# Graph kernel on one core: message biases and candidate kept in PSUM banks, step 2 placed anew

**Profiler page.** How to read it: one execution, slowest core, us unless ns; L and a number is a source line. 1 busy time by engine, 2 the same in 40 slices (tenths; PEclk the granted TensorE clock), 3 DMA queues, 4 the chain that set the end, 5 groups by cost and what they waited for, 6 DMA issues and landing times. The chain is left out here.

```text
span 3197.8 us, 64188 instructions
## 1 busy us (share of the span) xinstructions
PE 2930.7 (92%) x15190; PEld 2190.1 (68%) x15190; DVE 2733.8 (85%) x6069; ACT 2323.9 (73%) x4363; POOL 2322.0 (73%) x2606
## 2 busy tenths in 40 slices
PE   4999999999999999999979999799999688888886
PEld 3777777777777777777657777577777466666664
DVE  5999898989898989989869999699999577777775
ACT  3888888888888888888757777577777355555554
POOL 5777777777777777777677777467664477777775
PEclk9999999999999999999989999899999899999998
DMA  3444454545444344434345555456555344443332
GB/s 70 126 125 124 124 131 115 141 112 135 120 126 129 118 128 124 127 120 135 112 114 155 159 155 156 135 144 170 168 165 158 103 119 118 118 118 109 119 114 73
DMA packets 366639, 408.51 MB, mean 128 GB/s; under 512 B 55067, under 2 KB 237889, under 8 KB 366422
## 3 DMA queue, kind: packets, MB, share of 16 engines
q1 hardware_dynamic: 316374, 332.96, 33.6%
q0 software_dynamic: 50176, 74.63, 11.9%
HBM read 216.99 MB, written 193.15 MB: 128 GB/s over the span
## 5 line engine op out<-in xcount | busy, mean ns | idle before, releaser
L1188 POOL DMA_INDIRECT g<-table,at_all x588 | 723.5, 1230 | 315.8 <-issue 162.0
L125 PE MATMUL bank<-h,wt 128*128 128x512 f32 x882 | 414.0, 596 | 0.0
L1363 DVE COPY_PREDICATED msg<-mask,kept 128x512 f32<-128x512 uint8 x441 | 324.6, 736 | 57.7 <-ACT msg L1258 41.3
L1258 ACT ACTIVATE kept<-bank,bs 128x512 f32<-128x512 f32 x441 | 286.4, 687 | 14.4 <-PE bank L133 10.6
L503 POOL DMA_INDIRECT where<-rows_all,last_all x196 | 213.0, 1087 | 106.5 <-issue 84.7
L703 DVE SCALAR_TENSOR_TENSOR bank<-bank,bs,r 128x512 f32<-128x512 f32 x294 | 219.4, 746 | 81.8 <-ACT r L559 81.8
L1205 POOL DMA_INDIRECT out_rows<-for,last_all x196 | 219.8, 1122 | 77.8 <-issue 62.7
L125 PE MATMUL bank<-x1T,wt 128*128 128x512 f32 x588 | 270.4, 596 | 0.7 <-ACT x1T L554 0.7
L497 POOL DMA_INDIRECT xd<-x_rows,dst_all x196 | 215.0, 1097 | 70.7 <-issue 70.7
L160 PE MATMUL bank<-wt,h 128*128 128x128 f32 x1568 | 254.6, 275 | 0.0
L131 PE MATMUL bank<-g_hi,w_hi 128*128 128x512 f32 x588 | 241.9, 411 | 11.2 <-DVE g_lo L1351 8.8
(11 more groups left out here) (157 smaller groups left out, 9219.5 us busy)
## 6 DMA issues: line engine op xcount, KB each, us to landing
table<-hr SPq DMA_DIRECT2D x196, 256.0 KB, 3.5
h<-state SPq DMA_DIRECT2D x147, 256.0 KB
mask<-mask_d SPq DMA_DIRECT2D x147, 192.0 KB
xr<-x_rows SPq DMA_DIRECT2D x98, 256.0 KB, 3.0
table<-x1r SPq DMA_DIRECT2D x98, 256.0 KB, 4.7
out_rows<-or SPq DMA_DIRECT2D x98, 256.0 KB, 3.0
state<-new_h SPq DMA_DIRECT2D x98, 256.0 KB
table<-hrow SPq DMA_DIRECT2D x98, 256.0 KB
```

What stands on the lines that cost most here:

```text
L125: return nc.tensor.matmul(o, w(name, rows), operand, start=first, stop=last)
L1188: nc.gpsimd.indirect_dma_start(out=g[u][:, c, :], out_offset=None, in_=tables[s][:, :], in_offset=bass.IndirectOffsetOnAxis(ap=column(at_a ...
L1258: nc.scalar.activation(to[:, :], spare(f"t{kind}", t)[:, :], ACT.Identity, bias=b(f"et{kind}")).then_inc(e_ready, 1)
L1363: nc.vector.copy_predicated(msg[t.par][:, :], mask[t.par][:, kind - 1, :], kept[kind - 1][:, :]).then_inc(laid, 1)
```

**Old kernel.**

- median of three runs: 3247.1 us
- the profiled execution, its time: 3199.92 us
- its span in the profile: 3197.8 us
- mean granted clock of TensorE: 0.982 of full speed
- busy over the span: PE / DVE / ACT / POOL: 92% / 85% / 73% / 73%

**Reference program.**

```
x = layernorm(x + gnn0(x, edges))              # difference features, segment max, MLP
h = x
for _ in range(3):                             # STEPS
    t = einsum('nd,kod->kno', h, W_et) + b_et  # one product per edge type, 4 types
    a = segment_sum(t[etypes, src], dst)
    r = sigmoid(a @ Wir + h @ Whr + b);  z = sigmoid(a @ Wiz + h @ Whz + b)
    n = tanh(a @ Win + b_in + r * (h @ Whn + b_hn))
    h = (1 - z) * n + z * h
out = layernorm(x + sigmoid([h, x] @ i_w.T + i_b) * (h @ j_w.T + j_b))
```

**Patch.** In all three steps the message of type 1, 2 or 3 gets its bias in place in its bank, and VectorE lays it from that bank; the SBUF tiles `kept` and `n_` are gone, and the sum, the tanh and the product of the candidate stay in the candidate's bank. So banks come free after `laid` and `h_ready`, no longer after `e_ready` and `t2_ready`. In steps 0 and 1 type 0 comes first, the split of `h` on ScalarE ahead of the update gate, and the gathers of a tile are divided two and two between two rounds (they were three and one). In step 2 the final products and the gate trail by one round, VectorE's order is new, GpSimd scatters tile `o` (two before the current one) and does the power between its third and fourth scatter instead of after the first gather. The diff, whole:

```diff
@@ -999,8 +999,7 @@
             g, h, same, mask = (two(n, s_, d) for n, s_, d in (
                 ("g", rows, F32), ("h", cols, F32), ("same", cols, BF16), ("mask", [P, KT - 1, TILE], U8)))
             g_hi, g_lo, a_hi, a_lo, h_hi, h_lo = (two(n, cols, F32R) for n in ("g_hi", "g_lo", "a_hi", "a_lo", "eh_hi", "eh_lo"))
-            msg, a, r_, z_, t1_, n_, new_h = (two(n, cols) for n in ("msg", "a", "er_", "ez_", "et1_", "en_", "new_h"))
-            kept = [sbo(f"kept{k}", cols) for k in range(1, KT)]
+            msg, a, r_, z_, t1_, new_h = (two(n, cols) for n in ("msg", "a", "er_", "ez_", "et1_", "new_h"))
             zh_ = sbo("ezh_", cols)
             hrow, x1r, x1T, gate_, yo_, or_ = (two(n, s_) for n, s_ in (
                 ("hrow", rows), ("fx1r", rows), ("fx1T", cols), ("fgate", rows), ("fyo", rows), ("for_", rows)))
@@ -1050,12 +1049,13 @@
 
             def every_round(body):
 
-                for k in range(-2, ET + 1):
-                    body(*stages(0, k))
-
-
-            MESSAGE_OF_STEP = [[1, 0, 2, 3], [1, 0, 2, 3]]
-            EVICT_OF_STEP = [[1, 0, 2, 3], [1, 0, 2, 3]]
+                for k in range(-2, ET + 2):
+                    i = Tile(0, k)
+                    body(*[t if t.exists() else None for t in (i + (-2), i + (-1), i, i + 1, i + 2)])
+
+
+            MESSAGE_OF_STEP = [[0, 1, 2, 3], [1, 0, 2, 3]]
+            EVICT_OF_STEP = [[0, 1, 2, 3], [1, 0, 2, 3]]
             SPLIT_H = [True, True, False]
 
             for s in range(STEPS):
@@ -1072,22 +1072,22 @@
                 SPARE_OF_STEP = [
                     [
                         ("g", 1, (g_lo_ready, 1, n0, 0)),
-                        ("t1", 1, (e_ready, KT, n0, 0)),
-                        ("t0", 1, (e_ready, KT, n0, 1)),
-                        ("t2", 1, (e_ready, KT, n0, 2)),
-                        ("t3", 1, (e_ready, KT, n0, 3)),
+                        ("t0", 1, (e_ready, KT, n0, 0)),
+                        ("t1", 1, (laid, 3, n0, 0)),
+                        ("t2", 1, (laid, 3, n0, 1)),
+                        ("t3", 1, (laid, 3, n0, 2)),
                         ("rows", -1, (hrow_ready, 1, n0, 0)),
                     ],
                     [
                         ("g", 1, (g_lo_ready, 1, n0, 0)),
                         ("hn", 0, (t1_ready, 1, n0, 0)),
-                        ("in", 0, (t2_ready, 1, n0, 0)),
-                        ("t1", 1, (e_ready, KT, n0, 0)),
+                        ("i", -1, (gate_ready, 1, 0, 0)),
+                        ("j", -1, (yo_ready, 1, 0, 0)),
+                        ("t1", 1, (laid, 3, n0, 0)),
                         ("t0", 1, (e_ready, KT, n0, 1)),
-                        ("t2", 1, (e_ready, KT, n0, 2)),
-                        ("t3", 1, (e_ready, KT, n0, 3)),
-                        ("i", 0, (gate_ready, 1, 0, 0)),
-                        ("j", 0, (yo_ready, 1, 0, 0)),
+                        ("in", 0, (h_ready, 1, n0, 0)),
+                        ("t2", 1, (laid, 3, n0, 1)),
+                        ("t3", 1, (laid, 3, n0, 2)),
                     ],
                 ]
                 SPARE = SPARE_OF_STEP[1 if final else 0]
@@ -1156,15 +1156,15 @@
                                 sp.dma_start(edge_rows(tables[s + 1], t.n), hrow[t.par][:, :, :]).then_inc(h_stored[t.par], 16)
 
                         def edge_round(p, i, n, a):
+                            store_state(p)
+                            store_rows(p)
                             load_aux(a)
                             load_h(a)
-                            store_state(i)
-                            store_rows(p)
 
                         def last_round(p, i, n, a):
-                            load_x1(i)
-                            load_h(a)
-                            load_aux(a)
+                            load_aux(n)
+                            load_h(i)
+                            load_x1(p)
 
                         rounds(sp, last_round if final else edge_round)
                         if not final:
@@ -1213,24 +1213,24 @@
                                 freed(pool, f_ready, t.n - 1)
                                 nc.gpsimd.tensor_tensor(rs_[t.par][:, :], ve_[:, :], minus_half[:, :], ALU.pow).then_inc(rs_ready, 1)
 
-                        def edge_round(p, i, n, a):
-                            gather(n, 3, first=False)
+                        def edge_round(o, p, i, n, a):
+                            gather(n, 0, first=False)
+                            gather(n, 2, first=False)
                             find(a, 2)
+                            gather(a, 3, first=True)
+                            find(a, 3)
+                            gather(a, 1, first=False)
+
+                        def last_round(o, p, i, n, a):
                             gather(a, 2, first=True)
-                            find(a, 3)
                             gather(a, 0, first=False)
                             gather(a, 1, first=False)
-
-                        def last_round(p, i, n, a):
-                            gather(a, 3, first=True)
+                            gather(a, 3, first=False)
+                            scatter(o, 2, first=True)
+                            scatter(o, 0, first=False)
+                            scatter(o, 3, first=False)
                             rstd(p)
-                            gather(a, 0, first=False)
-                            gather(a, 2, first=False)
-                            gather(a, 1, first=False)
-                            scatter(p, 1, first=True)
-                            scatter(p, 0, first=False)
-                            scatter(p, 3, first=False)
-                            scatter(p, 2, first=False)
+                            scatter(o, 1, first=False)
 
                         every_round(last_round if final else edge_round)
                         if final:
@@ -1248,15 +1248,14 @@
                         def evict(t, kind):
                             if t is not None:
                                 act.wait_ge(t_full, KT * (n0 + t.n) + message_place[kind] + 1)
+                                bank = spare(f"t{kind}", t)
                                 if kind == 0:
                                     if not (isinstance(t.n, int) and t.n < 2):
                                         act.wait_ge(a_ready, na + t.n)
                                     to = msg[t.par]
                                 else:
-                                    freed(act, laid, 3 * (n0 + t.n - 1) + kind)
-                                    to = kept[kind - 1]
-                                nc.scalar.activation(to[:, :], spare(f"t{kind}", t)[:, :], ACT.Identity,
-                                                     bias=b(f"et{kind}")).then_inc(e_ready, 1)
+                                    to = bank
+                                nc.scalar.activation(to[:, :], bank[:, :], ACT.Identity, bias=b(f"et{kind}")).then_inc(e_ready, 1)
 
                         def high_a(t):
                             if t is not None:
@@ -1288,7 +1287,8 @@
                         def candidate(t):
                             if t is not None:
                                 act.wait_ge(t2_ready, n0 + t.n + 1)
-                                nc.scalar.activation(n_[t.par][:, :], n_[t.par][:, :], ACT.Tanh, bias=b("ih_n")).then_inc(n_ready, 1)
+                                bank = in_bank(t)
+                                nc.scalar.activation(bank[:, :], bank[:, :], ACT.Tanh, bias=b("ih_n")).then_inc(n_ready, 1)
 
                         def h_rows(t):
                             if t is not None:
@@ -1316,12 +1316,12 @@
 
                         def edge_round(p, i, n, a):
                             high_g(n)
+                            high_h(i)
                             update_gate(p)
-                            high_h(i)
                             candidate(p)
                             high_a(i)
+                            evict(n, 0)
                             evict(n, 1)
-                            evict(n, 0)
                             evict(n, 2)
                             evict(n, 3)
                             reset_gate(i)
@@ -1331,11 +1331,11 @@
                             gate(p)
                             high_g(n)
                             reset_gate(i)
-                            update_gate(i)
                             evict(n, 1)
                             evict(n, 0)
+                            update_gate(i)
+                            evict(n, 2)
                             candidate(i)
-                            evict(n, 2)
                             evict(n, 3)
                             out_rows(p)
                             high_a(n)
@@ -1361,7 +1361,7 @@
                                     v.wait_ge(laid, 3 * (n0 + t.n) + kind - 1)
                                 v.sem_inc(v_passed, 1)
```

(43 more changed lines are left out.)

**Outcome.** The edit saved 4.1% of the run time.

The changed kernel took 3084.53 us, the median of four runs (3083.36 to 3088.18). The kernel before took 3199.17, 3208.42, 3247.1 and 4304.2 us beside it (median 3227.76). The ratio of the means, which leaves out the run of 4304.2 us, is 0.9586 with a 95% interval of 0.9492 to 0.9681.

What follows compares the result with a forecast made beforehand. The prediction took VectorE and TensorE to bound steps 0 and 1 (no change) and GpSimd step 2, where removing the power's wait saves 49 x 0.68 = 33 us: 3200 - 33 = 3167 us, range 3130 to 3215.

Steps and rivals of the forecast that it cites:

- That GpSimd's own work stays at 10.4 us per tile and 2.45 us of gaps in step 2: Step 2: GpSimd's gathers, scatters and power keep 10.4 us per tile, plus 2.45 us of issue gaps.
- No change in steps 0 and 1: Steps 0 and 1: VectorE and TensorE are both full and lose no VectorE instruction; no change, by 10 us either way.
- That the power's place takes its wait away: Step 2, GpSimd: behind three scatters the power finds its variance made, saving 0.68 us per tile, 33 us.
- That a bank costs VectorE next to nothing as a source: VectorE: reading a bank costs next to nothing (sum 682 ns against 679); the three lays stay near 737 ns.
- That a loop of final products, gate and VectorE's list could keep part of the gain back: Step 2: the new order closes this loop up to the next state, at 12 to 13 us per tile.
- The slower side: Step 2 loop at 14.8 us per tile from VectorE waits, plus 0.1 us per bank lay: 3303 us; slower given 0.09.
- The base: Whole kernel: the time before the change, taken as 3200 us, from which the forecast subtracted.

**Why the prediction was wrong.**

**The main cause.** In steps 0 and 2 GpSimd held up the others, and the change did two things for it. Five VectorE instructions per tile read a PSUM bank in place of SBUF, which shortened GpSimd's DMA instructions. And its power no longer stands in front of gathers, which opened a loop of waits in step 2. Put back one by one: with constant SBUF sources in those five instructions and nothing else changed, the kernel took 3172.9 us instead of 3084.5; with the power alone put back after the first gather, 3545.5 us. Built up from the kernel before (medians of 3221 and 3230 us beside these runs): with the banks alone 3165.9 us, all of the gain in step 0; with the banks and GpSimd's new list for step 2, 3092.7 us.

**That GpSimd's own work stays at 10.4 us per tile and 2.45 us of gaps in step 2: the step that failed.** It is the term of the sum that was mis-sized. After the change it is 9.60 us (4 x 1.080 + 4 x 1.012 + 1.229) and 2.35 us of gaps, 11.95 in all, which is the period measured (11.91); 13.6 us before less 0.80 of work, 0.10 of gaps and 0.75 of waits. The 0.90 us are 44 us over 49 tiles. The durations were there to be doubted: the same gather took 1.193 us in step 2 and 1.411 in step 1 of the kernel before, single ones from 1.00 to 3.38 us. What made the difference is where VectorE read as a DMA began: over the three steps of the kernel before, the 256 DMAs that began while no VectorE instruction with two SBUF inputs ran took 1.01 us, the other 569 took 1.32.

The Trainium skill, in "SBUF — State Buffer", section "Who interferes with whom", says that a VectorE instruction with two SBUF inputs contends with a GpSimd instruction that reads SBUF, and one with at most one such input, outside the modes that use two ports, does not; the runs here agree, with 88 us between the two kernels that differ in this alone. The same section infers that `tensor_tensor` leaves descriptor generation alone. Here the measurement decides otherwise for indirect DMAs, which read their row numbers from an SBUF tile. In the changed kernel one takes 1.49 us where `a_lo`, a `tensor_tensor` of two SBUF tiles, is the only such instruction beside it:

```profile
2503.55 0.69 DVE L1379 TENSOR_TENSOR a_lo<-a,a_hi 128x512 fp32r<-128x512 f32 x1 [1.04 <-ACT a_hi L1265]
2503.62 1.49 POOL L1188 DMA_INDIRECT g<-table,at_all  x1 [0.30 <-issue]
```

Whether the reading of the row numbers or the making of the descriptors is held up is not shown.

**No change in steps 0 and 1: the other step that failed, for step 0.** I read the limit from step 1, where VectorE and TensorE are full, and it held there (395.4 and 394.6 us). Step 0 has two more DMAs per tile on GpSimd, and its own rows were not used: 8.88 us per tile was GpSimd's sum of work and gaps, not VectorE's. It fell by 32 us, which the banks alone give too (33 us). The new order of steps 0 and 1 added nothing to that; with constant SBUF sources in the changed kernel step 0 took 454.2 us, longer than the 426.2 before.

**That the power's place takes its wait away: right, and the placement gave more than that.** I took 0.68 us per tile, the wait that the profile showed, for 33 us. All waits of GpSimd in step 2 came to 0.75 us per tile, 36 us over the 48 tiles timed; with SBUF sources the whole placement took 51 us from them (652.7 to 601.3 us). With the banks alone the waits were 1.24 us per tile, 60 us; there the placement took 83 us (654.9 to 571.5). The 15 and 23 us above the waits come from GpSimd's own work and gaps, which the new order shortens as well, since its DMAs now fall at other places of VectorE's list: with the banks alone a scatter took 1.191 us, and with GpSimd's new list added 1.013. That the wait belonged to a loop, from power to gathers, landing, transposes, split, statistics and back in 13.85 us in one round, I had seen only in part. It shows in the kernel with the banks alone, where shorter gathers gave step 2 nothing.

**That a bank costs VectorE next to nothing as a source: right** (lays 737 and 738 ns). **That a loop of final products, gate and VectorE's list could keep part of the gain back: it did not**; GpSimd idled only in its issue gaps. **The slower side** did not come: neither longer lays nor waits between them.

**The base.** The sum started from 3200 us, the profiled run, which is among the fastest. The other runs of the kernel before lie between 3199 and 3258 us, but for one of 4304, and the medians of the later series are 3221 and 3230. So some 20 to 30 us of the distance between the changed kernel and those medians lie in the base that the sum started from, and the spread widens the interval of the ratio.

**What to carry to other kernels.**

Where GpSimd issues many indirect DMAs, read the length of its DMA instructions stretch by stretch and look at what VectorE does as the long ones begin; one operand of a VectorE instruction moved from SBUF to a PSUM bank may be worth more to GpSimd than to VectorE. Before a wait is priced, follow it round: if it leads back to itself, shortening one part of the loop may give nothing, and opening it gives the period less the next limit. That limit, here GpSimd's own work, is itself a measured time of the old order and can change with the new one. And read the limit of each stage from its own rows, even where two stages run nearly the same program.

**What the hardware showed that was not expected.**

- The length of a GpSimd DMA instruction depends on where VectorE reads: 1.03 us on average in step 1 with one SBUF input in the lays, `m` and `next_h`, 1.33 with two. With three of the five in SBUF the kernel lost 10 us (one run), with the other two 20, with all five 88. How a DMA gets its turn within a run of such instructions (after 1.5 us in some, 3.38 in others) stays open.
- GpSimd's power is held up too. In the kernel before, 45 powers began while no VectorE instruction with two SBUF inputs ran and took 1.04 us, and 4 began beside one and took 1.53. Where GpSimd's new list was put on the old lists of the other engines the mean was 1.58; in the round that I followed it started beside a product of two SBUF tiles.
- Shorter gathers did not shorten the loop of step 2: with 1.03 instead of 1.19 us each the tile stayed at 13.6 us. Over 45 rounds the third gather ended 0.66 us sooner after the power, and the time from its end to the transposes grew from 3.71 to 4.39 us; why was not tried.
